# GpSimd's scatters of a unit's second token wait for the state products of the unit three later

**Trace summary.** How to read it: one execution, slowest core, us unless ns; L and a number is a source line. 1 busy time by engine, 2 the same in 40 slices (tenths; PEclk the granted TensorE clock), 3 DMA queues, 4 the chain that set the end, 5 groups by cost and what they waited for, 6 DMA issues and landing times.

```text
span 820.8 us, 27821 instructions
## 1 busy us (share of the span) xinstructions
PE 774.9 (94%) x8906; PEld 591.8 (72%) x8907; DVE 537.3 (65%) x1714; ACT 478.2 (58%) x1250; POOL 540.8 (66%) x678
## 2 busy tenths in 40 slices
PE   9999999999999999999977779999999999999994
PEld 6566666665666665665654469999999999999741
DVE  3457788889888898889865525555555555555266
ACT  3446766667666766667644306665665566656356
POOL 5555688888888888888886623555555555455454
PEclk9999999999999999999998869999999999999998
DMA  5001102221122202221016313222222222221194
GB/s 179 14 29 43 43 26 64 60 71 44 41 61 67 64 28 62 60 71 50 22 35 222 107 53 83 76 64 66 65 65 65 63 68 62 63 70 39 38 406 180
DMA packets 48271, 61.40 MB, mean 75 GB/s; under 512 B 8594, under 2 KB 33432, under 8 KB 48048
## 3 DMA queue, kind: packets, MB, share of 16 engines
q1 hardware_dynamic: 39200, 42.83, 17.6%
q0 software_dynamic: 8704, 17.06, 6.2%
q10 hardware_dynamic: 272, 0.26, 0.1%
HBM read 37.73 MB, written 23.43 MB: 75 GB/s over the span
## 4 chain that ended last, share of the span: by engine, by line
PE 79%; DVE 7%; issue 6%; POOL 3%; DMA 2%; ACT 2%; SPq 1%; DVEq 0%; POOLq 0%; ACTq 0%
PE psB L630 16%; PE psO L642 16%; PE psO L566 6%; PE psP L342 6%; PE psO L559 5%; PE psP L333 3%; PE psB L501 3%; PE psB L459 3%; PE psO L347 2%; PE psP L429 2%; POOL dispatched_rows L1021 2%; PE psP L423 2%; PE psP L619 2%; PE psB L491 2%; PE psB L479 2%
## 5 line engine op out<-in xcount | busy, mean ns | idle before, releaser
L1044 POOL DMA_INDIRECT expert_results<-yw_all,row_tail x144 | 147.5, 1024 | 149.6 <-ACT yw_all L914 125.3
L904 ACT ACTIVATE hide<-psB,w_ring 128x128 f32<-128x128 f32 x432 | 126.3, 365 | 90.5 <-DVE hide L1375 61.9
L1021 POOL DMA_INDIRECT dispatched_rows<-rows,slot x128 | 130.3, 1018 | 35.2 <-issue 27.4
L630 PE MATMUL psB<-x1T,w_ring 128*128 128x128 f32 x1152 | 144.1, 279 | 3.0 <-issue 2.7
L642 PE MATMUL psO<-w_sb,hide 128*128 x1152 | 142.5, 277 | 0.2 <-issue 0.2
L630 PEld LDWEIGHTS psB<-x1T,w_ring 128*128 128x128 f32 x1152 | 136.1, 194 | 5.8 <-issue 5.0
L642 PEld LDWEIGHTS psO<-w_sb,hide 128*128 128x128 f32 x1152 | 134.2, 192 | 0.4 <-issue 0.3
L1001 POOL TENSOR_TENSOR w_ring<-w_ring,tot 128x128 f32<-128x128 f32 (+2 forms) x160 | 117.7, 757 | 0.0
L1365 DVE COPY w_ring<-w_sb 128x516 f32 x144 | 56.3, 433 | 81.1 <-issue 80.3
L1096 DVE SCALAR_TENSOR_TENSOR psP<-psP,cols,delta 128x512 f32<-128x512 f32 x80 | 57.3, 753 | 59.9 <-PE psP L342 59.9
L559 PE MATMUL psO<-x1T,mats 128*128 128x512 f32 x128 | 73.9, 661 | 2.6 <-ACT hide L863 2.6
(11 more groups left out here) (204 smaller groups left out, 1374.0 us busy)
## 6 DMA issues: line engine op xcount, KB each, us to landing
rows<-dispatched_rows SPq DMA_DIRECT2D x144, 66.0 KB
w_sb<-expert_results SPq DMA_DIRECT2D x5, 1024.0 KB, 10.7
h_res<-in_hidden SPq DMA_DIRECT2D x16, 256.0 KB, 3.0
out<-w_sb SPq DMA_DIRECT2D x16, 256.0 KB, 3.4
hT<-in_hidden_t SPq DMA_DIRECT2D x15, 256.0 KB, 3.9
w_sb<-in_w SPq DMA_DIRECT2D x14, 256.0 KB, 4.0
expert_results<-yw_all,row_tail POOLq DMA_INDIRECT x144
w_sb<-in_w SPq DMA_DIRECT2D x2, 1032.0 KB, 10.8
```

What stands on the lines that cost most here:

```text
L630: last = mm(up_ps(p)[:, c // 2, at:at + PART], w1b[w][s][:, c * 128:(c + 1) * 128], xTe[p][:, s * PART:(s + 1) * PART], start=True, stop=True)
L904: last = A(hide[p][:, c, s * PART:(s + 1) * PART], psB[:, 2 * p + c // 2, at:at + PART], ACT.Relu, bias=w1b[w][s][:, HIDDEN + c:HIDDEN + c ...
L1021: G.indirect_dma_start(rows_dram[:, :], bass.IndirectOffsetOnAxis(slot[u % 2][:, j, k:k + 1], 0), rows[k][u % 2][:, j, :], None).then_inc( ...
L1044: G.indirect_dma_start(back_dram[:, :], bass.IndirectOffsetOnAxis(row_tail[:, i, s, 1:2].bitcast(u32), 0), yw[i][:, s, :], None, bounds_ch ...
```

**Starting point.**

| | before |
|---|---|
| median of 3 runs | 824.67 us (823.29 to 825.11) |
| the profiled execution, its own time | 822.62 us |
| its span in the profile | 820.8 us |
| granted TensorE clock, mean | 0.976 |
| PE / VectorE / ScalarE / GpSimd busy | 774.9 / 537.3 / 478.2 / 540.8 us |
| GpSimd scatters L1021, 128 of them | 130.3 us; shortest 954, median 959, longest 1302 ns |
| from one unit's L501 products to the next one's, in the chain of waits | 249.43 to 275.74 us: 26.31 us |

**Reference program.**

```python
def step(S, xs):                       # one token; 4 heads, keys 16 wide, values 32
    r_t, k_t, v_t, w_t = xs
    o_t = jnp.einsum('bhk,bhkv->bhv', r_t, S) + jnp.sum(r_t * bonus * k_t, -1, keepdims=True) * v_t
    S = S * w_t[..., None] + k_t[..., None] * v_t[..., None, :]
    return (S, o_t)
...
x = _layernorm(x + attn(x))
# shared expert for all tokens, and each token's two best of 16 routed experts (128 -> 512 -> 128, relu)
x = _layernorm(x + shared_out + routed_out)
```

**Change tried.** In `c_scatter`, GpSimd waits before the two scatters of token j = 1 of unit u until TensorE has finished the state products of unit u+3. This holds for units 0 to 12; for units 13 to 15, and for the other three tokens, nothing changes.

```diff
             def c_scatter(u, j):
                 done(pool, "slots", u)
                 done(pool, "rows1", u)
+                if j == 1 and u + 3 < UNITS:
+                    done(pool, "kv_ps", u + 3)
                 pool.nop(nofuse=True)
                 for k in range(TOPK):
                     G.indirect_dma_start(rows_dram[:, :], bass.IndirectOffsetOnAxis(slot[u % 2][:, j, k:k + 1], 0),
```

**Forecast.** The prediction took a ring through TensorE, VectorE and GpSimd to bound the first part: 0.43 us delay less 0.35 us given back is 0.08 us a unit, 1 us in all. It forecast 825.8 us, range 822.5 to 830.5 us.

**After the run.** Run time went up by 2.0%.

The changed kernel takes 839.16 us (median of 8 runs, 838.17 to 840.45) against 822.43 us of the kernel before in the same measurements (8 runs, 821.32 to 825.11). The ratio is 1.0199, with a 95% interval of 1.0184 to 1.0215: 16.7 us slower, outside the forecast range.

The account below looks back on a forecast made before the run.

Parts of the forecast that it names:

- The ring: First part: TensorE's second level waits for VectorE, held while GpSimd multiplies, so a GpSimd delay is paid nearly in full.
- some 0.2 us from release to start: Token 1's first scatter starts this long after the state products end at 270.62, at about 270.85, 0.43 us later.
- The collision given back: Third scatter, shifted past VectorE's product L1154, takes about 0.95 us instead of 1.30, giving back 0.35 us a unit.
- this risk: Second scatter, shifted to about 272.22, meets VectorE's product starting at 272.85 and takes over the loss: 5.6 us remain, 830.3 us.

**Why the prediction was wrong.**

The main cause of the 16.7 us is that GpSimd runs 1.26 us later in each of 12 steady units, on a ring of waits (GpSimd, VectorE, TensorE and back) that the whole first part goes round: 1.11 us because its first scatter starts late behind the wait, and 0.15 us because a collision with a product of VectorE moved to another scatter and grew. A unit takes 27.50 instead of 26.31 us, 14.3 us over 12 units. The prediction had 0.08 us a unit and 1 us in all.

- **The ring was right.** The prediction said that TensorE's second level waits for VectorE, which is held until GpSimd's products end, and that a delay of GpSimd is paid nearly in full. With an idle operation that started GpSimd's scatters 0.96 us later and no new wait, less the 0.35 us of the collision it avoided, 0.61 us should be paid, and a unit grew by 0.56 us, on average by 0.59 us. With the same wait at a place where it is already met, the kernel took 822.94 us against 822.62 us before. With VectorE's pair product moved ahead of the operation that is held, the kernel without the wait became 3.9 us faster, and the wait still cost 18.2 us: TensorE then waits for GpSimd's products directly.
- **The term that failed: "some 0.2 us from release to start".** This term was mis-sized. 0.2 us is the gap behind an operation of GpSimd's own. The scatter started 0.92 us after the state products had ended. With a tiny product between wait and scatter, that product started after 0.26 us and the scatter still only after 0.95 us, so the release itself came early. So the delay was 1.11 us and not 0.43 us. Over 13 units that is 14.4 us instead of 5.6 us. The kernel before showed this at another place, in the expert part, where each scatter waits for ScalarE; the timeline has it:

```profile
602.48 0.69 ACT L914 ACTIVATE yw_all<-K,row_tail 128x128 f32<-128x128 f32 x2 [0.32 <-DVE K L1384]
603.98 1.05 POOL L1044 DMA_INDIRECT expert_results<-yw_all,row_tail  x1 [1.20 <-ACT yw_all L914]
```

  ScalarE ends at 603.17 us and the scatter starts 0.81 us later; in all 70 such waits of this trace it is 0.81 to 0.83 us.
- **The collision given back: right for the delay assumed, not for the real one.** The prediction took the 1.30 us scatter to become 0.95 us. With a delay of 0.42 us, made by three tiny products and no wait, that happened, and a unit took on average 26.40 instead of 26.30 us, 0.10 us more, where 0.08 us was forecast. With the real 1.11 us the second scatter started 0.04 us behind the start of VectorE's product and took 1.45 us. The prediction had named this risk, but with the second scatter at 272.22 us it would have begun before the product, and such a scatter stays short.
- **The end of the first part was not counted.** Behind the last full unit the rows wait for scatters to land, and the delay isn't given back. It cost 1.5 us in the changed kernel: 0.64 us of lateness, and 0.74 us because TensorE's granted clock fell from 1.00 to 0.50 ahead of its next products and not in the middle of them. It cost 2.7 us in the kernel with the 0.42 us delay.

That this last kernel took 825.88 us, just the 825.8 us of the forecast, is luck. The forecast was 1 us on top of 824.67 us, the median of three runs; the same kernel before has a median of 822.43 us over eight runs. The kernel with the short delay was 3.3 us slower than before, and only 1.1 us of that came from the units.

VectorE's product place_of grew from 1.25 to 2.51 us, and it shows up in the chain after the change. In both kernels it ends 0.16 us behind GpSimd's products, so it seems to be held by them too. It doesn't set the pace: VectorE reaches z_std early enough to be held there for 1.40 us, longer than the 0.87 us before.

The last of the 13 waits shows more about the 0.9 us. There the state products end while GpSimd is still at o_rstd. From the changed kernel:

```profile
439.85 2.93 POOL L1008 TENSOR_TENSOR o_rstd<-o_var,minus_half 128x16 f32<-128x16 f32 x1
...
441.23 1.08 PE L479 MATMUL psB<-w_sb,k_tok 128*32 128x128 f32 x32 [0.71 <-ACT k_tok L799]
...
443.22 1.46 POOL L1023 DMA_INDIRECT dispatched_rows<-rows,slot  x1 [0.43 <-issue]
```

The products end at 442.31 us and o_rstd at 442.78 us, and the scatter starts 0.91 us after the products, only 0.44 us after o_rstd. With the tiny product it is 0.94 us at this place, and with the pair product moved 0.90 us. Without the wait the scatter started 0.20 us behind o_rstd here, 0.67 us after the products. So the 0.9 us count from the release, and they can pass beside an operation that is running. What GpSimd does in them stays open. The Trainium skill, page "Perfetto Trace Analysis", section "DMA Instruction — SWDGE (GPSIMD)", states that the profiler has no start marker for such a DMA, so the row's start should be read with care; the end of the first scatter and the start of the second are later by the same 1.1 us, so the time is lost in fact.

**What to carry to other kernels.**

Price a wait by the kind of instruction behind it: look in the trace for the same kind of instruction behind a true wait, and take that gap, not the gap in a busy queue. Here a release would cost nothing only if it came some 0.7 us before the end of the operation ahead of the scatter (an estimate from 0.9 us less the 0.2 us gap). When an engine's operation is short on work and long in time, compare its end with the end of GpSimd's operation; the chain shows such a hold only as "issue", and it can carry the ring of the whole pipeline. A collision that a shift removes must be recomputed with the real shift, for all operations near it, since a few hundredths of a microsecond decide which one starts first.

**What the runs showed of the hardware.**

- An indirect DMA of GpSimd starts 0.81 to 0.95 us after another engine ends that it waited for (0.81 to 0.83 us in 70 waits for ScalarE, 0.90 to 0.95 us for TensorE), a small product 0.23 to 0.26 us after TensorE and 0.17 to 0.18 us after VectorE. Behind GpSimd's own product the DMA starts after 0.16 to 0.20 us, behind another indirect DMA after 0.30 us.
- The 0.90 to 0.94 us count from TensorE's end even where GpSimd was still busy with another operation for the first 0.47 us.
- A scatter that begins while VectorE's product of two operands in SBUF (128x512, 0.66 us) runs ends 1.49 to 1.51 us after the product's start: started 0.04, 0.09 and 0.20 us behind it, it took 1.45, 1.42 and 1.30 us. Started 0.09 us before it, it took 0.96 us.
- A VectorE operation on 128x4 elements took 1.15 us before and 1.69 us after the change, with its end within 0.03 us of the end of GpSimd's products; it took 0.17 us where GpSimd was idle.
